# Linear-attention pieces moved to later places in a fixed four-engine schedule, with the context ahead of the query transposes

### Which function is being tuned?

```python
def _L0_attn_ref(x, t, w_qkv, mem_kv, w_out, b_out, g_out, g_pre):
    xn = rmsnorm(x, g_pre)
    q, k, v = jnp.split(xn @ w_qkv, 3, axis=-1)
    q, k, v = map(to_heads, (q, k, v))
    k = jnp.concatenate([mk, k], axis=-1)
    v = jnp.concatenate([mv, v], axis=-1)
    q = jax.nn.softmax(q, axis=-2) * SCALE
    k = jax.nn.softmax(k, axis=-1)
    context = jnp.einsum('bhdn,bhen->bhde', k, v)
    out = jnp.einsum('bhde,bhdn->bhen', context, q)
    out = out.transpose(0, 3, 1, 2).reshape(b, n, HIDDEN)
    return rmsnorm(out @ w_out + b_out, g_out) + x

h = _L0_tok_ref(x, ...)                                    # sampling attention
h = h + _L0_attn_ref(_layernorm(h, axis=-1), ...)          # linear attention
h = h + _L0_ffn_ref(_layernorm(h, axis=-1), ...)           # gates, 16 experts, layer norm
```

### Which lines change?

Idle places are added before and taken from between the attention pieces of TensorE, ScalarE and VectorE, and the context matmuls (`ek`, `va` and the memory rows) with their readers come ahead of the transposes of the normalised queries, so the two exchange their turns on `cb` (7 and 8). The last piece of TensorE goes from place 38 to place 42 of the 42 that there are before the drain, the first from 5 to 10. Two streams of the queries get one idle place more. `idle(n)` is moved, word for word, ahead of `queries`; that hunk is left out. The diff:

```diff
--- before.py
+++ after.py
@@ -420,6 +420,10 @@
                     last.then_inc(xa_filled, 1)
                     yield
 
...
             def queries(n):
                 u = XA_USES - 5
 
@@ -432,9 +436,7 @@
                     last.then_inc(xa_filled, 1)
                     u += 1
                     yield
-                yield
-                yield
-                yield
+                yield from idle(4)
 
                 pe.wait_ge(h_ready, n + 1)
                 for j in range(2):
@@ -478,16 +480,12 @@
                                   sampT[g % 2][half, q * 128:(q + 1) * 128], wkv[half, :], start=True, stop=True)
                 last.then_inc(kv_filled, 1)
 
...
             def halves(t):
                 return slice((t % 2) * C, (t % 2 + 1) * C), slice(t // 2 * 128, (t // 2 + 1) * 128)
 
             def attention(i, j):
                 f0 = i * (2 * CB_USES) + j * CB_USES
-                yield from idle(4)
+                yield from idle(9)
 
                 pe.wait_ge(xn_ready, i * 2 + j + 1)
                 if past(i, 2 * CB_USES, j * CB_USES):
@@ -495,7 +493,7 @@
                 for q in range(4):
                     last = transpose(cb[:, q * 128:(q + 1) * 128], xn[:, 2 * q:2 * q + 2, :].rearrange("p t c -> p (t c)"))
                 last.then_inc(cb_filled, 1)
-                yield from idle(2)
+                yield
 
                 pe.wait_ge(cb_emptied, f0 + 1)
                 for a in range(2):
@@ -525,22 +523,22 @@
                         last = mm(cb[:, at:at + 256], xnT[half, tok], wqkv[half, 2:4, :].rearrange("c n d -> c (n d)"),
                                   start=True, stop=True)
                     last.then_inc(cb_filled, 1)
-                    yield from idle(2)
+                    yield from idle(2 - u)
+
+                pe.wait_ge(cb_emptied, f0 + 6)
+                for t in range(TILES):
+                    mm(cb[:, 0:HID + 1], ek[:, t, :], va[:, t, :], start=(t == 0), stop=False)
+                mm(cb[:, 0:HID + 1], emem[:, :], mvT[:, :], start=False, stop=True).then_inc(cb_filled, 1)
+                yield from idle(3)
 
                 pe.wait_ge(qn_ready, i * 2 + j + 1)
-                pe.wait_ge(cb_emptied, f0 + 6)
+                pe.wait_ge(cb_emptied, f0 + 7)
                 for t in range(TILES):
                     last = transpose(cb[:, t * 128:(t + 1) * 128],
                                      qs[:, t * HEADS:(t + 1) * HEADS, :].rearrange("p h d -> p (h d)"))
                 last.then_inc(cb_filled, 1)
                 yield
 
-                pe.wait_ge(cb_emptied, f0 + 7)
-                for t in range(TILES):
-                    mm(cb[:, 0:HID + 1], ek[:, t, :], va[:, t, :], start=(t == 0), stop=False)
-                mm(cb[:, 0:HID + 1], emem[:, :], mvT[:, :], start=False, stop=True).then_inc(cb_filled, 1)
-                yield from idle(3)
-
                 pe.wait_ge(cb_emptied, f0 + 8)
                 transpose(cb[:, 0:128], cmT[:, :]).then_inc(cb_filled, 1)
                 yield
@@ -554,7 +552,7 @@
                 for t in range(TILES):
                     last = mm(cb[:, t * 2 * C:(t + 1) * 2 * C], qnT[:, t * 128:(t + 1) * 128], ms[:, :], start=True, stop=True)
                 last.then_inc(cb_filled, 1)
-                yield from idle(10)
+                yield from idle(11)
 
                 pe.wait_ge(x2one_ready, i * 2 + j + 1)
                 pe.wait_ge(cb_emptied, f0 + 11)
@@ -570,7 +568,7 @@
                     at = (t % 2) * 512 + t // 2 * E
                     last = mm(cb[:, at:at + E], xnT[half, tok], gatew2[half, :], start=True, stop=True)
                 last.then_inc(cb_filled, 1)
-                yield from idle(6)
+                yield from idle(7)
 
                 pe.wait_ge(gates_ready, i * 2 + j + 1)
                 pe.wait_ge(cb_emptied, f0 + 13)
@@ -744,6 +742,10 @@
                 square(sq_, seed, scale ** 0.5)
                 return nc.scalar.activation(half, seed, ACT.Copy, scale=-0.5 * scale ** 0.5)
 
...
             def queries(n, par):
                 u = XA_USES - 5
 
@@ -807,27 +810,23 @@
                 act.wait_ge(score_ready, i * 4 + q + 1)
                 nc.scalar.activation(sc[:, :, :, :], sc[:, :, :, :], ACT.Exp).then_inc(score_exp, 1)
 
...
             def attention(i, j):
                 f0 = i * (2 * CB_USES) + j * CB_USES
                 n2, n3 = i * 4 + 2 * j, i * 6 + 3 * j
                 banks = cb[:, :].rearrange("p (a r) -> p a r", a=2)
-                yield
+                yield from idle(4)
 
                 act.wait_ge(cen_ready, n2 + 1)
                 square(sq[:, :, :], cen[:, :, :]).then_inc(sq_done, 1)
-                yield
+                yield from idle(2)
 
                 act.wait_ge(dev_ready, n3 + 1)
                 rsqrt_seed(st8[:, 0:2, :], st8[:, 2:4, :], st8[:, 4:6, :], st8[:, 6:8, :], LN_SCALE).then_inc(seed_ready, 1)
-                yield from idle(2)
+                yield from idle(3)
 
                 act.wait_ge(cb_filled, f0 + 1)
                 copy(xnT[:, :], cb[:, 0:512]).then_inc(cb_emptied, 1)
-                yield from idle(2)
+                yield
 
                 act.wait_ge(cb_filled, f0 + 2)
                 copy(ek[:, :, :].rearrange("p t c -> p (t c)"), cb[:, :]).then_inc(cb_emptied, 1)
@@ -855,10 +854,11 @@
                         act.wait_ge(qmax_done, i * 2 + j + 1)
                         nc.scalar.activation(qs[:, :, :], qs[:, :, :], ACT.Exp).then_inc(eq_done, 1)
                     yield
-
-                act.wait_ge(cb_filled, f0 + 7)
+                yield from idle(2)
+
+                act.wait_ge(cb_filled, f0 + 8)
                 copy(qnT[:, :], cb[:, :]).then_inc(cb_emptied, 1)
-                yield from idle(4)
+                yield
 
                 act.wait_ge(cb_filled, f0 + 9)
                 nc.scalar.activation(cm[:, :], cb[:, 0:128], ACT.Copy, scale=float(HD) ** -0.5).then_inc(cb_emptied, 1)
@@ -1070,6 +1070,10 @@
                 yield from link(V.scalar_tensor_tensor(w, var, eps, sq_, ALU.add, ALU.mult))
                 yield from link(V.scalar_tensor_tensor(r, w, 3.0, half, ALU.subtract, ALU.mult))
 
...
             def queries(n, par):
                 yield END
                 yield END
@@ -1097,8 +1101,7 @@
                 yield from link(V.tensor_scalar(os_[:, :, :], os_[:, :, :], 1.0, None, ALU.add))
                 yield from link(V.reciprocal(os_[:, :, :], os_[:, :, :]))
                 tt(os_[:, :, :], os_[:, :, :], oc[:, :, :], ALU.mult).then_inc(h_ready, 1)
-                yield END
-                yield END
+                yield from idle(3)
 
                 dve.wait_ge(xa_emptied, n * XA_USES + XA_USES)
                 yield from link(tt(px[:, :, :].rearrange("p n a -> p (n a)"), px[:, :, :].rearrange("p n a -> p (n a)"),
@@ -1169,10 +1172,6 @@
                 tt(h0[q // 2][:, (q % 2) * 4:(q % 2) * 4 + 4, :], vs[:, :, 0:C], vs[:, :, C:2 * C],
                    ALU.add).then_inc(av_read, 1)
 
...
             def attention(i, j):
                 hj, h1j = h0[j][:, :, :], h1[j][:, :, :]
                 f0 = i * (2 * CB_USES) + j * CB_USES
@@ -1180,20 +1179,20 @@
 
                 dve.wait_ge(av_read, i * 4 + 2 * j + 2)
                 yield from centre(hj, cen[:, :, :], st8[:, 12, :], C, cen_ready)
-                yield END
+                yield from idle(2)
 
                 dve.wait_ge(sq_done, n2 + 1)
                 yield from link(V.reduce_sum(st8[:, 12, :], sq[:, :, :], AX))
                 yield from link(V.tensor_scalar(st8[:, 0, :], st8[:, 12, :], 1.0 / C, EPS, ALU.mult, ALU.add))
                 V.scalar_tensor_tensor(st8[:, 1, :], st8[:, 0, :], 1e-24, st8[:, 12, :], ALU.mult, ALU.max).then_inc(dev_ready, 1)
-                yield END
+                yield from idle(2)
 
                 dve.wait_ge(seed_ready, n3 + 1)
                 yield from newton(st8[:, 12:14, :], st8[:, 2:4, :], st8[:, 4:6, :], st8[:, 6:8, :], st8[:, 0:2, :])
                 tt(xln[:, :, :], cen[:, :, :], bc(st8[:, 12, :], C), ALU.mult)
                 V.memset(xn[:, :, 0], 1.0)
                 tt(xn[:, :, 1:C], cen[:, :, 1:C], bc(st8[:, 13, :], C - 1), ALU.mult).then_inc(xn_ready, 1)
-                yield from idle(5)
+                yield from idle(3)
 
                 dve.wait_ge(cb_emptied, f0 + 2)
                 yield from link(V.reduce_max(mx[:, 0:1], ek[:, :, :].rearrange("p t c -> p (t c)"), AX))
@@ -1211,16 +1210,16 @@
                 yield from link(V.reduce_sum(qst[:, 1, :], qs[:, :, :], AX))
                 yield from link(V.reciprocal(qst[:, 2, :], qst[:, 1, :]))
                 tt(qs[:, :, :], qs[:, :, :], bc(qst[:, 2, :], HD), ALU.mult).then_inc(qn_ready, 1)
-                yield from idle(4)
-
-                dve.wait_ge(cb_filled, f0 + 8)
+                yield from idle(2)
+
+                dve.wait_ge(cb_filled, f0 + 7)
                 yield from link(V.reciprocal(rs[:, 0:1], cb[:, HID:HID + 1]))
```

(15 more changed lines are left out.)

### What did one profiled run look like?

One profiled execution on the slowest core, in us unless ns is written; L12 is line 12 of the kernel. 1 busy time (PEld: TensorE's weight loads), 2 busy tenths in 40 slices (PEclk: granted clock), 3 DMA queues, 4 the chain that ended last, 5 costly groups with the idle time before them and its releaser, 6 DMA issues.

```text
span 3806.6 us, 97736 instructions
## 1 busy us (share of the span) xinstructions
PE 3268.3 (86%) x37664; PEld 2841.1 (75%) x37664; DVE 2677.4 (70%) x4576; ACT 2127.9 (56%) x4401; POOL 2243.5 (59%) x2052
## 2 busy tenths in 40 slices
PE   2566989889898988989899898989889898998987
PEld 1355878778787877878787787878778787877776
DVE  1148687777768777776877777687777768678863
ACT  1234656556465655656566565656656565665554
POOL 0277767576665657666565766656576665657700
PEclk9977999999999999999999999999999999999999
DMA  5793948567393755739376583937658393663300
GB/s 154 215 345 106 302 122 255 169 188 227 118 294 103 246 168 171 239 117 289 112 226 193 164 248 96 298 122 222 200 157 253 101 296 117 216 188 90 95 4 7
DMA packets 682088, 688.14 MB, mean 181 GB/s; under 512 B 76156, under 2 KB 599408, under 8 KB 665072
## 3 DMA queue, kind: packets, MB, share of 16 engines
q1 hardware_dynamic: 583280, 412.66, 35.5%
q0 software_dynamic: 98304, 268.57, 22.3%
HBM read 406.34 MB, written 274.73 MB: 179 GB/s over the span
## 4 chain that ended last, share of the span: by engine, by line
PE 51%; DVE 20%; ACT 10%; issue 7%; DMA 4%; SPq 4%; POOL 3%; ACTq 0%; DVEq 0%; POOLq 0%
PE hb L604 10%; PE yb L619 8%; PE st L459 8%; PE xa L394 5%; PE hb L477 4%; DVE kv_sb L1054 4%; ACT hid L920 4%; DMA img<-x_dram 3%; POOL gath L368 3%; DVE wbuf L1054 3%; PE cb L394 3%; PE xt L394 3%; PE xa L416 2%; ACT kv_sb L716 2%; PE cb L540 2%
## 5 line engine op out<-in xcount | busy, mean ns | idle before, releaser
L368 POOL DMA_INDIRECT gath<-corner_map,idx x2048 | 2243.3, 1095 | 1369.7 <-issue 732.8
L1054 DVE TENSOR_TENSOR wbuf<-gath,w 128x1024 f32<-128x1024 f32 x512 | 613.2, 1222 | 224.1 <-PE st L459 154.9
L920 ACT ACTIVATE hid<-hb 128x1024 f32<-128x1024 f32 x512 | 525.0, 1025 | 311.6 <-PE hb L604 298.8
L604 PE MATMUL hb<-xgT,w 64*128 64x128 f32 x8192 | 609.5, 289 | 95.5 <-ACT kv_sb L716 95.5
L604 PEld LDWEIGHTS hb<-xgT,w 64*128 64x128 f32 x8192 | 524.4, 193 | 194.3 <-issue 192.8
L619 PE MATMUL yb<-hid,w 128*64 128x128 f32 x8192 | 580.8, 284 | 93.2 <-ACT hid L920 45.3
L619 PEld LDWEIGHTS yb<-hid,w 128*64 128x64 f32 x8192 | 456.0, 140 | 181.2 <-ACT hid L920 102.3
L459 PE MATMUL st<-id_sb,wbuf 128*128 128x128 f32 x4096 | 533.2, 286 | 67.0 <-issue 43.3
L459 PEld LDWEIGHTS st<-id_sb,wbuf 128*128 128x128 f32 x4096 | 471.0, 147 | 97.0 <-issue 75.1
L394 PE MATMUL xa<-id_sb,img 128*128 128x128 f32 x2048 | 350.4, 297 | 115.4 <-DVE outb L1400 58.4
L716 ACT ACTIVATE sampT<-st 128x512 f32<-128x512 f32 x256 | 152.3, 595 | 507.7 <-PE st L459 507.7
(11 more groups left out here) (191 smaller groups left out, 3987.3 us busy)
## 6 DMA issues: line engine op xcount, KB each, us to landing
corner_map<-rows SPq DMA_DIRECT2D x224, 1024.0 KB
img<-x_dram SPq DMA_DIRECT2D x128, 1024.0 KB
gath<-corner_map,idx POOLq DMA_INDIRECT x2048
corner_map<-rows SPq DMA_DIRECT2D x32, 960.0 KB
out_dram<-outb SPq DMA_DIRECT2D x32, 256.0 KB
interp_sb<-interp_dram SPq DMA_DIRECT2D x1, 1024.0 KB
w<-w_dram SPq DMA_DIRECT2D x1, 512.0 KB
w<-w_dram SPq DMA_DIRECT2D x2, 252.0 KB
```

What stands on the lines that cost most here:

```text
L368: pool.indirect_dma_start(gath[s][:, p, :], None, corner_maps[par].rearrange("y x c -> (y x) c"), bass.IndirectOffsetOnAxis(idx[par][:, g, ...
L604: last = mm(hb[:, a * 512 + n * F:a * 512 + (n + 1) * F], w1[half, 4 * h + n, :], xgT[half, 4 * h + n, :], start=True, stop=True)
L920: nc.scalar.activation(hid[:, :, :, :].rearrange("p a n f -> p (a n f)"), hb[:, :], ACT.Relu).then_inc(h_relu, 1)
L1054: return V.tensor_tensor(out_, a, b, op)
```

### How long did it take before?

| | before |
|---|---|
| median of 3 runs | 3817.34 us |
| profiled execution | 3808.43 us, span 3806.6 us |
| PE busy | 3268.3 us (86%) |
| PEld busy | 2841.1 us (75%) |
| DVE busy | 2677.4 us (70%) |
| ACT busy | 2127.9 us (56%) |
| POOL busy | 2243.5 us (59%) |
| chain that ended last | PE 51%, DVE 20%, ACT 10%, issue 7% |

### Did it help?

The edit cost 17.6% of the run time.

The kernel after took 4483.89 us (median of 4 runs), the kernel before 3811.17 us beside it (median of 4): a ratio of 1.1762, 95% interval 1.1723 to 1.1801. The prediction was 3750 us, within 3675 to 3812.

What follows compares the result with a forecast made beforehand. TensorE was taken to set the pace in one half of each pair, round trips between engines in the other. Off 3817 us came 43 us (queries) and 24 us (keys and values), giving 3750 us, range 3675 to 3812.

Steps and rivals of the forecast that it cites:

- TensorE's waits for the queries and for the copy of keys and values: TensorE's attention waits: two thirds of 64.4 us (43) and a quarter of 95.5 us (24) go, together about 67 us.
- the distances of ScalarE's pieces: Places by which ScalarE's attention pieces stand behind VectorE's results: from 0 or 1 to 3 to 5.
- VectorE's wait for the context: VectorE's 149.4 us before the context's row sum should mostly go as the context comes ahead.
- part of the gain would return elsewhere: VectorE's pieces, now 2 or 3 places before results they need, bring part of the 149.4 us back; no size given.
- VectorE's own gain: What VectorE saves by waiting less for the context, entered in the sum as nothing.
- The strongest way to the other side: VectorE early at ten points per attention weighs samples late; 3 us lost in each of 32, about 3845 us; slower: 0.08.
- The ceiling: Most that could be gained: one half's extra idle time, about 14 us in each of some 16 pairs, near 225 us.
- the half: Half of a pair without image-chunk transposes, TensorE busy 93.91 of 112 us, waiting on round trips; there the change can pay.

### Why was the prediction wrong?

**The main cause.** The change put TensorE's and ScalarE's attention pieces later but left VectorE's nearly where they were, so that at all twelve round trips (VectorE makes something, another engine works on it, VectorE reads the result back) VectorE stands 2 or 3 places before the result is made (before: never). A place is one of the six slots of a step at which an engine takes its next attention piece. VectorE runs in order, so what stands behind such a wait is late too, above all the gate-weighted expert inputs, which TensorE transposes only 2 and 4 places after VectorE writes them. TensorE's wait for them grew from 2.2 to 699.3 us, and the time from 3811 to 4484 us. With those inputs multiplied one step ahead into a second buffer, and every attention piece left where the change had put it, the kernel took 3944 us; the same edit on the kernel before gave 3791 us. So about 520 to 540 of the 673 us hang on this one deadline: the gate inputs, due 2 places after they are written.

**TensorE's waits for the queries and for the copy of keys and values shrink by about 67 us.** The two rows went from 64.4 and 95.5 us to 2.3 and 6.1, 151 us together, more than was forecast. But the second fall is not shown to be a gain. With the gate inputs made a step ahead the same row was 113.0 us again, and with only the context ahead of the query transposes it was 100.3; with the twelve read-backs put at their results' places it stayed low, at 12.2. The prediction also put the distances of ScalarE's pieces one too low (0 or 1 before, 3 to 5 after; counted from the programs they are 1 or 2 and 4 to 6), on which its sum does not rest.

**VectorE's wait for the context mostly goes.** Right: 149.4 to 55.0 us. The prediction gave it no value of its own. The exchange had one: with only the context ahead and the query transposes 2 places later the kernel took 3729 us, 82 us less than before.

**The prediction saw that VectorE's pieces would stand 2 or 3 places before the results they need, and said that part of the gain would return elsewhere.** This is the step that failed: the sum has no term for it ("VectorE's own gain I take as nothing"), and the one consumer of VectorE's late work that is named, the transposes of the weighed samples, is not the one that lost the time. Six rows of VectorE's waits rose from 210 to 1118 us, and TensorE's wait for what stands behind them, the gate inputs, from 2.2 to 699.3 us. VectorE did have idle time, busy 86.79 and 79.04 of 112 us in the two halves, but the share of busy time does not say when the slack falls: a stand of 9.54 us at place 21 was followed by 11.2 us of work in one stretch, and TensorE had to wait 5.74 us for the gate inputs at the end of it.

**The strongest way to the other side: samples weighed late, about 3845 us.** The right kind of failure with the wrong consumer and a seventh of the size. It counted ten early places where there are twelve, and 3 us in each of 32 attentions; TensorE's wait for the gate inputs was 699.3 us, 21.9 in each, and the kernel lost 673 us, 21.0 in each. Its sum also is loose: 32 times 3 us put on 3750 makes 3846, but 3 us "beyond the gain" put on 3817 makes 3913. The wait of the sample transposes for weighed samples rose only from 23.8 to 48.3 us, and by the program those samples are weighed most of a step ahead. The gate inputs have the shorter deadline, and the prediction never counted it. Twelve early stands of 2 or 3 places against a margin of 2 would have spoken for slower.

**The ceiling and the half.** The prediction placed the effect in the half that has idle time and took 14 us in each of 16 pairs as the most that could move. That bounds a gain, not a loss: both halves grew from 112 to 132 us.

**The clock.** Of the 675 us of span, 459 are TensorE standing idle and 216 the same matmuls taking longer. Ahead of a wait of 5.74 us the granted clock was 1.00 and four transposes took 0.60 us; behind it the clock was 0.50, the lower of its two levels (1.2 instead of 2.4 GHz), and four took 1.12 us. All nine waits for the gate inputs in the same pair of images, 2.80 to 11.92 us long, were followed by such a stretch at 0.50. Over the two halves the clock was 0.85 and 0.94, where it had been 0.91 and 0.98. The Trainium skill, page TensorE: Matmul & The Clock Gate, section HAM oscillation, describes a loop that waits for DMA in each turn and so starts the matmuls of every turn at the slow clock. The trace agrees, though the wait here is for VectorE: nine of nine in that pair. The lower clock need not be all of the 216 us: with the gate inputs made a step ahead the mean clock was 0.951 as before, and TensorE was still busy 50.5 us longer than before.

The Trainium skill, page PSUM — Partial Sum Buffer, section Engine vs sequencer instructions, calls the queues of ScalarE and VectorE strict first in, first out. The trace agrees: VectorE did none of the 11.2 us of work that stood behind the wait of 9.54 us until the wait was over, though part of it, the work on the samples (`kv_sb`), does not use what it waited for.

**Where the loss sits.** With the read-backs from place 21 on put back at their results' places the kernel took 4007 us (477 us less), with those up to the context 4458 us (26 us less), with both 3941 us. Those up to the context gained little by themselves. One part of the reason is that their shift made the other direction short: VectorE's key maximum stood only 2 places ahead of TensorE's use of it, and TensorE waited 59.9 us there. It is not the whole reason: added to the read-backs from place 21 on, the same shift gave 66 us (4007 to 3941), with that wait at 61.4 us.

**What stays open.** With all twelve read-backs put at their results' places 133 us of the loss remain, beside waits of 160 us for the gate inputs, 61 for the key maximum and 80 for the experts' activations (45 before). Which of the later TensorE and ScalarE places makes them, and what the one place more in the queries does, no run told apart. Nor was it tried to give the read-backs back the 1 or 2 places of margin that nine of them had before; at the same place VectorE still waited 130.8 us for the gate logits (67.0 before). The times of 3944, 4007 and 4458 us are of one run each; four runs of the kernel after spread over 4 us (4480 to 4485) and four of the kernel with all twelve matched over 11 us, so the smallest difference read from them, 26 us, is small but more than either spread.

### What carries over to other kernels?

In a fixed schedule of in-order engines a place has two sides. Moving a consumer behind its producer also moves every result that the producer's engine reads back; list each round trip in both directions, and count none as free because the waiting engine has idle time. Behind a new wait look for the piece with the shortest deadline, also in streams that the change does not touch, and compare its margin with the wait. A part that only takes a wait away, here the context ahead of the query transposes, is worth trying without the shift around it.

### What was not expected of the hardware?

How much longer the same 37664 matmuls take once TensorE is idle more. In the kernel after it was idle 459 us more than before and busy 216 us more, at a mean granted clock of 0.889 instead of 0.951: 0.47 us for each further microsecond of idleness. The other kernels gave no fixed rate. With the gate inputs made a step ahead TensorE was idle 85.0 us more and busy 50.5 us more, at an unchanged 0.951; with all twelve read-backs put at their results' places 79 and 63 us more, at 0.938; with only the context ahead of the query transposes it was idle 50 us less and busy 32 us less, at 0.961. That is 0.47 to 0.80 us, and the mean clock alone does not tell which.
